# Token comparison of expert pairs fed by DMA, and the last shared-expert product moved behind two pairs

### What does this kernel compute?

```python
x = x + layernorm(attention(layernorm(x)))
x = x + layernorm(ffn(layernorm(x)))

# ffn on t tokens: 64 experts, top 6, at most 64 tokens per expert
scores = softmax(x @ gate_w.T); topk_w, topk_idx = top_k(scores, 6)
# the first 64 tokens (in order) that chose an expert go through it
g = silu(buf @ w_gate[e]); u = buf @ w_up[e]; d = (g * u) @ w_down[e]
y = sum over the chosen experts of topk_w * d
y = y + (silu(x @ sh_gate.T) * (x @ sh_up.T)) @ sh_down.T      # shared expert
```

### Which lines change?

1. The product that spreads the first expert's tokens is gone. SP stores the rows of the first experts from `tok2` to DRAM (32 rows of 64 numbers), waits for it, and reads them back with two broadcasts of 4 KB to each of 64 partitions (`firsts`). DVE compares out of `firsts`; at pair 0 it waits for them.
2. `shared_down(LAST, k)` is moved behind `expert_out(1)` on PE and ACT, with banks `s1` and `f` of its own use, and its stores behind the loads of pairs 12 and 13 on SP. PE waits there for `act_made` and `atr_made` of pair 1.
3. ACT takes the turns of pairs 0 and 1 between the fourth and the fifth `gate_up`.
4. POOL issues two gathers ahead of the `gate_low` steps, and the other five behind them.

```diff
             store_rows(LAST)
-            store_ffn(LAST, 0)
-            store_ffn(LAST, 1)
-
+            sp.wait_ge(slots_made, 1)
+            sp.dma_start(firsts_dram.rearrange("o (j c) -> (o j) c", c=CAP), tok2[0:NE:2, 0:CAP]
+                         ).then_inc(dma_firsts, 16)
+            sp.wait_ge(dma_firsts, 16)
+            sp.wait_ge(dma_x2, 16 * NB)
+            n = NP // 2 * CAP
+            for k in range(2):
+                sp.dma_start(firsts[k][CAP:2 * CAP, :, :].rearrange("p j c -> p (j c)"),
+                             firsts_dram[:, k * n:(k + 1) * n].to_broadcast([CAP, n])).then_inc(dma_firsts_in, 16)
             for j in range(NW, NP):
                 load_pair(j)
+
+                if j == NW + 1:
+                    store_ffn(LAST, 0)
+                    store_ffn(LAST, 1)
...
             for k, n in gates[EARLY:]:
                 gate_up(LAST, k, n)
-            for k in range(2):
-                shared_down(LAST, k)
...
                 if j > 1:
                     pe.wait_ge(act_made, j - 1)
+                else:
+
+                    _, _, taken, u = use("gu", LAST, j, 2 * (1 - j))
+                    pe.wait_ge(taken, u + 1)
+                if j == 3:
+                    pe.wait_ge(last_down[0].taken, 1)
                 pe.wait_ge(xt_made, j + 1)
-
-                mm(bk[CAP:2 * CAP, 2 * F:2 * F + CAP], ident[0:NE, 2 * j:2 * j + 1].to_broadcast([NE, CAP]),
-                   tok2[0:NE, 0:CAP], start=True, stop=True)
...
                 expert_out(j)
+                if j == 1:
+
+                    pe.wait_ge(act_made, 2)
+                    pe.wait_ge(atr_made, 2)
+                    for k in range(2):
+                        shared_down(LAST, k)
...
-            for n in range(NF):
-                for k in range(2):
-                    gate_up(LAST, k, n)
-            for k in range(2):
-                shared_down(LAST, k)
+            gates = [(k, n) for n in range(NF) for k in range(2)]
+            for k, n in gates[:4]:
+                gate_up(LAST, k, n)
...
             expert_turn(0)
             expert_turn(1)
+            for k, n in gates[4:]:
+                gate_up(LAST, k, n)
             expert_act(0)
...
+                if not j:
+                    dve.wait_ge(dma_firsts_in, 32)
+                k, m = divmod(j, NP // 2)
+                dve.tensor_scalar(same[r][at_, :], firsts[k][at_, m, :], second[at_, 0, j:j + 1], None,
                                   ALU.is_equal).then_inc(same_made, 1)
...
-            for j in range(NX - 1):
+            for j in range(2):
                 gather(j)
             for n in range(NF):
                 for k in range(2):
                     gate_low(LAST, k, n)
+            for j in range(2, NX - 1):
+                gather(j)
```

More of the change, by code:

```diff
@@ L54, in build @@
     x2_dram = nc.dram_tensor("x2_rows", [NT, E], F32, kind="Internal").ap()
+    firsts_dram = nc.dram_tensor("first_tokens", [1, NE // 2 * CAP], F32, kind="Internal").ap()
     sums = nc.dram_tensor("ffn_sums", [2 * SUMROWS, E], F32, kind="Internal").ap()
@@ L163, in build @@
         assert at[0] <= heads_at
+        at[0] = w_where[NWA - 1]
+        firsts = [place("firsts0", [P, NP // 2, CAP], F32)]
+        assert at[0] <= weights_end
+        at[0] = heads_end
+        firsts.append(place("firsts1", [P, NP // 2, CAP], F32))
+        assert at[0] <= stage_at
         at[0] = stage_at
@@ L217, in build @@
         dma_ffn = [sem(f"dma_ffn{k}") for k in range(2)]
+        dma_firsts, dma_firsts_in = sem("dma_firsts"), sem("dma_firsts_in")
         dma_w = [sem(f"dma_w{s}") for s in range(NW)]
@@ L322, in build @@
                 next_use("gu", LAST, k, u)
-        for k in range(2):
-            next_use("sd", LAST, k)
         def use(*step):
-            u, place_ = divmod(USE[step], len(ring))
-            c = ring[place_]
+            if step[0:2] == ("sd", LAST):
+                u, c = 0, last_down[step[2]]
+            else:
+                u, place_ = divmod(USE[step], len(ring))
+                c = ring[place_]
             return c.bank, c.full, c.taken, u
+        last_down = [Chan(bank[n], sem(f"down{k}_full"), sem(f"down{k}_taken")) for k, n in enumerate(("s1", "f"))]
         EARLY = len(RING)
@@ L692, in shared_down @@
                 ah, al = lanes[lane][2:4]
-                pe.wait_ge(taken, u)
+                if b < LAST:
+                    pe.wait_ge(taken, u)
                 pe.wait_ge(a_low[lane], NF * nth(b, k) + NF)
@@ L796, in activations_turn @@
                     pe.wait_ge(atr_made, j - 1)
+                if j == 3:
+                    pe.wait_ge(last_down[1].taken, 1)
                 pe.wait_ge(act_made, j + 1)
@@ L1412, in expert_act @@
                 at_ = slice(CAP, 2 * CAP)
-                dve.tensor_scalar(same[r][at_, :], bk[at_, 2 * F:2 * F + CAP], second[at_, 0, j:j + 1], None,
+                if not j:
+                    dve.wait_ge(dma_firsts_in, 32)
+                k, m = divmod(j, NP // 2)
+                dve.tensor_scalar(same[r][at_, :], firsts[k][at_, m, :], second[at_, 0, j:j + 1], None,
                                   ALU.is_equal).then_inc(same_made, 1)
```

### What does the profiler show before the change?

One profiled execution on the slowest core, in us unless ns is written; L12 is line 12 of the kernel. 1 busy time (PEld: TensorE's weight loads), 2 busy tenths in 40 slices (PEclk: granted clock), 3 DMA queues, 4 the chain that ended last, 5 costly groups with the idle time before them and its releaser, 6 DMA issues. The chain is left out here.

```text
span 1480.8 us, 27233 instructions
## 1 busy us (share of the span) xinstructions
PE 1361.3 (92%) x9155; PEld 1201.8 (81%) x9155; DVE 1097.2 (74%) x3547; ACT 837.9 (57%) x2283; POOL 775.2 (52%) x1022
## 2 busy tenths in 40 slices
PE   3899999999999999999999999999999994599960
PEld 2799999999999999999999999999999994454430
DVE  4767686889778977897788778887888776544338
ACT  4666665666666665666666666665666662144334
POOL 2555564546555655565555555565556552345544
PEclk9899999999999999999999999999999997699885
DMA  8100000100010001000100010001000037389866
GB/s 288 49 1 1 15 15 9 33 22 15 2 40 23 15 1 41 23 15 1 41 22 5 12 40 23 1 16 40 23 1 15 26 101 237 104 257 309 254 174 282
DMA packets 49610, 95.97 MB, mean 65 GB/s; under 512 B 4193, under 2 KB 36418, under 8 KB 49474
## 3 DMA queue, kind: packets, MB, share of 16 engines
q1 hardware_dynamic: 43330, 84.80, 17.1%
q0 software_dynamic: 6144, 9.44, 3.1%
HBM read 67.74 MB, written 26.48 MB: 64 GB/s over the span
## 5 line engine op out<-in xcount | busy, mean ns | idle before, releaser
L1494 POOL TENSOR_TENSOR prob<-prob,rinv 128x512 f32<-128x512 f32 (+3 forms) x512 | 366.5, 726 | 350.9 <-DVE rinv L1159 348.0
L870 ACT ACTIVATE prob<-prob,negmax 128x512 f32<-128x512 f32 (+3 forms) x512 | 282.8, 555 | 9.0 <-DVE negmax L1152 8.0
L1481 POOL TENSOR_TENSOR q_l<-q_sum,q_h 128x128 fp32r<-128x128 f32 (+1 forms) x256 | 183.5, 738 | 27.2 <-ACT q_h L850 25.1
L532 PE MATMUL bank_o<-pt_h,v_h 128*128 128x128 f32 (+3 forms) x512 | 179.5, 351 | 0.0
L532 PE MATMUL bank_o<-pt_h,v_l 128*128 128x128 f32 (+3 forms) x512 | 165.2, 323 | 0.0
L532 PE MATMUL bank_o<-pt_l,v_h 128*128 128x128 f32 (+3 forms) x512 | 164.9, 322 | 0.0
L532 PE MATMUL bank_y<-wo_h,o_h 128*128 128x256 f32 x512 | 143.9, 281 | 2.6 <-DVE o_l L1170 2.4
L532 PE MATMUL bank_y<-wo_h,o_l 128*128 128x256 f32 x512 | 143.5, 280 | 0.0
L532 PE MATMUL bank_y<-wo_l,o_h 128*128 128x256 f32 x512 | 143.2, 280 | 0.0
L879 ACT ACTIVATE pt_h<-bank_t 128x512 fp32r<-128x512 f32 (+3 forms) x210 | 90.0, 429 | 84.3 <-PE bank_o L532 66.7
L886 ACT ACTIVATE o_h<-bank_o,bkv_s 128x512 fp32r<-128x512 f32 x128 | 88.0, 688 | 81.2 <-PE bank_o L532 80.8
(11 more groups left out here) (378 smaller groups left out, 4239.0 us busy)
## 6 DMA issues: line engine op xcount, KB each, us to landing
w_gu<-in_w_in SPq DMA_DIRECT2D x32, 704.0 KB
w_dn<-in_w_out SPq DMA_DIRECT2D x32, 352.0 KB
xio<-in_x SPq DMA_DIRECT2D x16, 512.0 KB, 3.9
token_table<-rows SPq DMA_DIRECT2D x8, 640.0 KB, 3.7
ffn_sums<-keys SPq DMA_DIRECT2D x4, 1024.0 KB
x_rows<-xio SPq DMA_DIRECT2D x8, 512.0 KB, 2.9
ffn_sums<-ytr SPq DMA_DIRECT2D x16, 256.0 KB, 2.1
fx<-x_rows SPq DMA_DIRECT2D x8, 512.0 KB
```

Source lines behind the costliest of these rows:

```text
L532: return pe.matmul(o, l, r, start=start, stop=stop, skip_group_check=True)
L870: act.activation(p_, p_, ACT.Exp, bias=negmax[:, r, i:i + 1], scale=-1.0, accum_out=rsum[:, r, i:i + 1]).then_inc(exp_made, 1)
L1481: pool.tensor_tensor(l_[:, cols], q_sum[:, cols], plain(h_)[:, cols], ALU.subtract).then_inc(pos_low, 1)
L1494: pool.tensor_tensor(p_, p_, rinv[:, r, i:i + 1].to_broadcast([P, (i + 1) * P]), ALU.mult).then_inc(prob_made, 1)
```

### How long did it take before?

| what | value |
|---|---|
| median of 3 runs | 1482.34 us (1476.15 to 1488.79) |
| profiled execution, its own time | 1482.58 us |
| its span | 1480.8 us |
| mean granted clock of PE | 0.958 |
| PE, DVE, ACT, POOL busy | 92%, 74%, 57%, 52% of the span |

### What was predicted before the run?

PE was taken to bound the pairs, except from 1326.50 to 1396.25, where scatters, each awaiting the landing two before, do. Scatter 5 earlier by 5.5 plus 2.1 at the end gave 7.6 off 1482.58: 1475.0 us, range 1465 to 1484.

### What happened to the run time?

Run time stayed within half a per cent, down by 0.39%.

The changed kernel's median is 1478.04 us (20 runs, 1471.07 to 1480.33) against 1482.03 for the kernel before (20 runs). The medians differ by 4.0 us. The ratio, estimated from all runs, is 0.9961 with a 95% interval of 0.9944 to 0.9978: 5.8 us less, between 3 and 8. The forecast was 1475.0, 7.6 less than the profiled execution before.

What follows compares the result with a forecast made beforehand.

Steps and rivals of the forecast that it cites:

- The rivals at 1477 and 1479 us: 1477: pace stays at 3.81 us per pair, chance 0.06; 1479: the start doesn't gain, chance 0.12.
- The start: Up to pair 3's weight products: they start at 1298.6 instead of 1307.26, 8.6 us earlier.
- The firsts: Store and two reads of first tokens: in by 1279.4, DVE asks near 1287; no wait taken, range 0 to 6 us.
- The product: Token product removed from PE: pace 3.81 to 3.56 us per pair; 28 x 0.25 = 7.1 us if PE bound throughout.
- Scatter 0: First scatter waits for the shared expert's late stores, landing at 1302.5; it moves by 4.8 us only, not 8.6.
- The scatter chain: Scatter 5 at 1321.0 instead of 1326.50, 5.5 us earlier; from there landings and stage length stay as before.
- The last pairs: Pairs after 1396.77, taken as PE's: nine steps 0.25 us shorter, of which at most 2.1 us arrive at the end.
- (c): Stage from 1326.50 to 1396.25, bound by scatters waiting for the one two before; its exit moves by 5.5 us.
- Whole gain: Rival: PE's gain arrives whole, 8.6 from the start plus 7.1 from the product, 1466.9 us; chance 0.14.
- Longer landings: Rival: weights asked for sooner lengthen landings of scatters 5 to 18 to 10.7 us, giving 1487 us; chance 0.08.
- No gain at the start: Rival: pairs 0 and 1 stutter, clock stays low through the shared down, 4.2 us more; 1479 us, chance 0.12.
- pace unchanged: Rival: another step fills the product's gap, pace stays at 3.81, the end loses its 2.1; 1477 us, chance 0.06.

Runs made afterwards that it cites:

- experiment 5: Changed kernel with four copies of the sums, so four scatters may be in flight; half of the pairs' sums left out of the result; 1458.78 us.
- experiment 8: Kernel of experiment 4 with three useless token products per pair on PE in pairs 6 to 21; 1475.72 us.
- 10: Kernel of experiment 4 with eight dsum buffers instead of four, still two scatters in flight; 1472.32 us, 0.9935 of before.
- 6: Changed kernel without loading the down weights of pairs 12 to 31 (those of earlier pairs are used), a third less weight traffic; 1455.44 us.
- experiment 1: Kernel before with only the token product removed (first tokens through DRAM), nothing moved; 1482.18 us, ratio 0.9997.
- Experiment 12: Kernel of experiment 6 (down weights of pairs 12 to 31 not loaded) with the token product per pair put back; 1463.31 us against 1455.44.
- experiment 3: Kernel before with only POOL's order changed: two gathers, the a_l steps, then five gathers; 1476.60 us, ratio 0.9963.
- experiment 4: Kernel before with POOL's gathers reordered and the token product removed, shared down still ahead of the pairs; 1475.05 us, ratio 0.9943.

### Why was the prediction right, and where it wasn't?

The outcome lay in the range and near the forecast: 7.6 us were said, 5.8 (3 to 8) measured by the ratio, 4.0 by the medians. Part of this is luck. Counted from the first gather, the profiled executions have scatter 5 2.7 us earlier instead of 5.5, the stretch from 5 to 18 1.6 us shorter instead of as long, and that from 18 to 31 3.8 us shorter instead of 2.1, and not by the product: 8.1 in all where 7.6 were said, of misses that cancel. The rivals at 1477 and 1479 us lie as near the median of 1478.04; only the stages tell them apart. By its steps:

- **The start.** Right: pair 3 at 1298.49 (1298.6 said), 8.3 of the 8.6 us when counted from the first gather. The clock rose sooner than I counted (16 products in 4.32 us, where the low clock takes 5.2), and 1.05 us of that went into a wait for gather 2, which I had landing in time. The 36 products of the shared down ran at full speed, in 4.5 us (4.2 said).
- **The firsts.** Right. The store landed in 1.7 us and the reads in 3.8 and 5.0, so they were in by 1280.1 and DVE asked at 1286.7.
- **The product.** Mis-sized: its removal takes 0.36 us from a step, not 0.25 (3.45, not 3.56). I had taken the distance of the product to its successor; the step of PE shrank by more. It did not matter, since PE waits for scatters later on. (28 x 0.25 is 7.0, not 7.1.)
- **Scatter 0.** The mechanism was right: it waits for the late stores. The term "it lands at 1302.5" was mis-sized. I used 2.1 us for the landing, from stores with nothing beside them, though I had two pairs of weights on their way at that time; it took 4.6, and POOL issued scatter 0 0.8 us after it, at 1304.67, though the store was issued at 1299.3, 1.2 us sooner than I had. Counted from the first gather scatter 0 moved 2.1 us, not 4.8.
- **The scatter chain.** Scatter 5 was said 5.5 us earlier; it was 3.2, or 2.7 from the first gather. (Its time before, 1326.50, stands in rows 2, not 6.) The length from 5 to 18 was said to stay (60.4), it was 58.9. That the chain holds this stage, and that it is the rule of two in flight, is shown by experiments 5, 8 and 10; that its landings are long because of the weights, by 6. ACT's first wait for a scatter was said for pair 9 or 10. It came at pair 4, since scatter 0 was late while PE was early, so that the four buffers were full at once:

```profile
1312.67 0.38 ACT L1054 ACTIVATE dsum<-bank_t 64x256 f32<-64x256 f32 x1 [4.26 <-DMA ffn_sums<-dsum,idx_s]
```

- **The last pairs.** I gave 2.1 us to the removed product there. This is the step that failed: the stage isn't PE's alone once PE is faster. In experiment 1 ACT waited for landings in it (8.5 us from 1399 on), and in the changed kernel a landing stands in the chain there again:

```profile
1402.95 7.55 DMA ffn_sums<-dsum,idx_s
```

  So there was no one exit of (c) near 1391 either. In the changed kernel ACT's waits paused after 1381.89 and came back from 1402.70 to 1410.52. Experiment 1 gives 0.0 in all, with an interval of about 4 us to either side, so the 2.1 can't be excluded by it, but the stretch from scatter 18 to 31 was 46.0 us with the product removed and 45.8 before. In the changed kernel it was 42.0, and with the product kept and the moves made 42.3. One profiled execution each is little, as this stretch varies most (40.6 to 55.0).
- **Whole gain** (1466.9). Excluded: a ratio of 0.989 is far outside the interval. Its premise, that traffic fills the engines in (c), held (304 GB/s with two and with four in flight), but the landings didn't get shorter. Experiment 12 shows when it would have come: 7.9 us of product, once landings are short.
- **Longer landings** (1487). Did not happen. PE asked for weights sooner, and the landings had a median of 8.6 us, none above 10.1. The Trainium skill, page DMA: Bandwidth & Descriptors, section Queues, rings and completion order, says that a DMA engine takes turns between the queues that have work, a packet at a time. By that rule a longer backlog of weights alone doesn't slow a scatter and the stage keeps its length; 58.9 after 60.4 agrees, loosely, as kernels with the same traffic had 56.8 to 61.3.
- **No gain at the start, pace unchanged.** Neither: see the rows of PE above.

As far as the intervals tell, nothing of the gain comes from moving the shared down. Issuing five gathers later gave 5.5 us alone (experiment 3), as much as all edits together. What stays open is whether placing the shared down behind pair 1 costs anything: experiment 4 had scatter 5 4 us earlier without it, but the medians, 1475.05 and 1478.04, have overlapping intervals.

### What carries over to other kernels?

When the busiest engine is 92% busy, look for the chain of each stage before taking work from it: here some 60 us belonged to scatters, of which only two may be in flight, beside weights that filled the DMA engines; nearly ten us more work on PE changed nothing that could be measured. A cheap test of such a claim is to add useless work to the engine (experiment 8) or to allow more in flight (experiment 5); then compare the rate in the same window, to see whether the engines moved more or only served something else first. And take a DMA's landing from a row with the same traffic beside it: one of 256 KB took 2.1 us alone and 4.6 to 6.1 beside weights.

### What did the runs show of the hardware?

- **Scatters of 128 rows of 1 KB, added in DRAM.** Between 1323 and 1388 us they landed after a median of 6.6, 8.6 or 10.9 us: with a third less weights beside them, with all of them, and with four in flight.
- **Like DMA shares, unlike rates.** Beside scatters, gathers and weights the share was 1.02 and 1.05 at 304 GB/s, with two and with four in flight (experiment 5). In the changed kernel, while the loads of `fx` ran, the share was 1.07 at 372 GB/s. So a share near 1 doesn't name one rate; it hangs on what is moved.

```profile
1405.00:1410.00 5.00, 5.00 (x34) 2.79 (x30) 2.21 (x10) 1.73 (x5) 2.41 (x2) 1.00 1.07 372
```

- **The clock can stay down while PE is busy.** In the profiled execution of experiment 3, after a stall near 1386 us, PE worked without a gap and still at 1.2 GHz for nearly four pairs: three steps of 6.93 us and one of 5.89 instead of 3.81. Its weight products, then its windows (clock, DMA share and GB/s last):

```profile
1388.73 2.62 PE L532 MATMUL bank_s<-w_gu,xt 128*64 128x352 f32 x8
1395.65 2.62 PE L532 MATMUL bank_s<-w_gu,xt 128*64 128x352 f32 x8
1402.58 2.62 PE L532 MATMUL bank_s<-w_gu,xt 128*64 128x352 f32 x8
1409.51 2.62 PE L532 MATMUL bank_s<-w_gu,xt 128*64 128x352 f32 x8
1415.40 1.41 PE L532 MATMUL bank_s<-w_gu,xt 128*64 128x352 f32 x8
```

```profile
1380.00:1400.00 20.00, 18.15 (x76) 7.87 (x74) 5.61 (x22) 6.06 (x19) 10.71 (x9) 0.67 0.79 211
1400.00:1420.00 20.00, 20.00 (x89) 8.73 (x90) 6.70 (x27) 6.15 (x17) 8.64 (x7) 0.65 0.71 216
```

  That cost about 11 us (three steps of 3.1 and one of 2.1), and this execution was 7 us above its kernel's median. After the stall at 1382 the changed kernel had one slow pair (1385.19 to 1390.40). Such a difference may be behind the 10 us by which runs of one kernel differ; it was not tested.
